# Convolution and first norm of a vision tower one image further ahead

### What is the reference?

```python
h = tok(x)                      # (8, 256, 256): gray, two 3x3 Scharr filters, (|e0| + |e1|) / 2
h = h + block(layernorm(h))     # 16 heads of 16, rope, causal window of 125, residual; then 256->1024->256 with gelu
h = h + moe(layernorm(h))       # 16 experts of width 128, top 4 per token, and one shared expert
...
def block(x):                   # x = layernorm(h), one image of 256 tokens at a time
    n = layernorm(x) * n1w + n1b
    Q, K, V = rope(n @ wq.T), rope(n @ wk.T), n @ wv.T
    a = softmax(Q @ K.T / 4 + mask) @ V
    x = x + (a @ wo.T) * ls1
    n2 = layernorm(x) * n2w + n2b
    return x + (gelu(n2 @ w1.T + b1) @ w2.T + b2) * ls2
```

### What does the change do?

Image `i+2` is convolved in step `i`, one filter in unit 5 and one in unit 6, where step `i` convolved image `i+1` in unit 0. The sum of edges of image `i+2` stands in unit 8 of VectorE, its inverse root and first norm in unit 10. Step `i` starts with the turn of image `i+1`'s first norm (unit 0), the output projection of image `i-1` is in unit 1, the q/k projection in unit 2, the V projection in unit 4, rope in 3 and 4, statistics in 3, the second norm in 5, the tokens in 6. Image 1 is convolved ahead of step 0, step 6 convolves nothing, and the waits that guard `Fb` follow the new order.

```diff
...
 NG = 4
+TURN_AT, OUT_AT, QK_AT, V_AT, CONV_AT, HIGH_AT = 0, 1, 2, 4, (5, 6), (5, 6)
+ROPE_AT, STATS_AT, NORM2_AT, TOKENS_AT, EDGE_AT, ROOT_AT = (3, 4), 3, 5, 6, 8, 10
...
-            def conv(m, v):
-                pe.wait_ge(sem["gray_ready"], m + 1)
-                w(pe, sem["qkT_act"], 4 * m)
-                w(pe, sem["qkT_dve"], 4 * m)
-                for f in range(2):
-                    for dx in range(3):
-                        for n, (left, right) in enumerate(((0, 0), (0, 1), (1, 0))):
-                            pe.matmul(Fb[f][:], bands[:, left, f, dx], gray[:, v, right, :, dx:dx + D],
-                                      start=(dx == 0 and n == 0), stop=False)
-                    if f == 0:
-                        pe.wait_ge(halo_loaded[v], 24 * NT * (m - v) + 48 * NT)
-                    for t in range(NT):
-                        mm = pe.matmul(Fb[f][:, t * D:t * D + D], halo_band[:, 1, f, t],
-                                       halo[:, v, t],
-                                       start=False, stop=(t == NT - 1))
-                    mm.then_inc(sem["conv_done"], 1)
+            def conv(m, v, f):
+                if f == 0:
+                    pe.wait_ge(sem["gray_ready"], m + 1)
+                    w(pe, sem["rope_terms"], 6 * m)
+                else:
+                    w(pe, sem["v_ready"], 2 * m)
+                for dx in range(3):
+                    for n, (left, right) in enumerate(((0, 0), (0, 1), (1, 0))):
+                        pe.matmul(Fb[f][:], bands[:, left, f, dx], gray[:, v, right, :, dx:dx + D],
+                                  start=(dx == 0 and n == 0), stop=False)
+                if f == 0:
+                    pe.wait_ge(halo_loaded[v], 24 * NT * (m - v) + 48 * NT)
+                for t in range(NT):
+                    mm = pe.matmul(Fb[f][:, t * D:t * D + D], halo_band[:, 1, f, t], halo[:, v, t],
+                                   start=False, stop=(t == NT - 1))
+                mm.then_inc(sem["conv_done"], 1)
 
             def turn(dst, src):
 
...
 
             def norm_turn(m):
                 pe.wait_ge(sem["xhat_ready"], NT * (m + 1))
+                w(pe, sem["qkT_dve"], 4 * m)
                 turn(Fb[0], xhat).then_inc(sem["xT_done"], 1)
 
             def project_qk(m, t):
...
                 pe.wait_ge(sem["rope_terms"], 6 * m + 3)
                 project(Fb[1], hT, wv).then_inc(sem["v_done"], 1)
 
-            def turn_qk(m, n):
+            def turn_qk(m, n, ahead):
 
                 t, qk, half = n // 4, n // 2 % 2, n % 2
                 pe.wait_ge(sem["rope_low"], 4 * m + 2 * t + qk + 1)
                 if n == 0:
                     pe.wait_ge(sem["v_ready"], 2 * (m + 1))
+                    if ahead:
+                        pe.wait_ge(sem["abs_ready"], 2 * (m + 1) + 2)
                 if n == 1:
                     pe.wait_ge(sem["rope_terms"], 6 * m + 6)
                     w(pe, sem["h2_ready"], KC * (m - 1))
...
                                       qks[:, t, qk, heads].rearrange("p h a d -> p (h a d)").bitcast(F32), idf[:])
                 mm.then_inc(sem["qkT_done"], 1)
 
-            def project_out(l, front):
+            def project_out(l):
 
                 pe.wait_ge(sem["ao_ready"], 2 * (l + 1))
                 pe.wait_ge(sem["wo_scaled"], 1)
-                if front:
-                    pe.wait_ge(sem["abs_ready"], 2 * (l + 3))
                 project(Fb[1], aoT, wo).then_inc(sem["wo_done"], 1)
 
-            def norm2_turn(l, front):
+            def norm2_turn(l, front, ahead):
                 pe.wait_ge(sem["xhat2_ready"], NT * (l + 1))
                 if front:
                     pe.wait_ge(sem["rope_terms"], 6 * (l + 3))
+                if ahead:
+                    pe.wait_ge(sem["abs_ready"], 2 * (l + 3) + 1)
                 turn(Fb[0], xhat).then_inc(sem["x2T_done"], 1)
 
             def scores(i, u, n):
...
                     pe.wait_ge(sem["raw_saved"], f)
                 hidden_column(0, f, Fb[1][:])
 
-            def step(i, u, front, tail):
+            def step(i, u, front, tail, ahead):
                 for n in range(UNITS):
                     if n + 2 < UNITS:
                         scores(i, u, n + 2)
-                    if front and n == 4:
+                    turn_probs(i, n)
+                    if front and n == TURN_AT:
                         norm_turn(i + 1)
-                    turn_probs(i, n)
                     if n == 4:
                         attend(i, u, 0)
                     if not front and n in RAW_SLOTS:
                         raw_column(RAW_SLOTS.index(n))
-                    if front and n == 0:
-                        conv(i + 1, 1 - u)
-                    if tail and n == 2:
-                        project_out(i - 1, front)
-                    if front and n == 4:
+                    if tail and n == OUT_AT:
+                        project_out(i - 1)
+                    if front and n == QK_AT:
                         project_qk(i + 1, 0)
                         project_qk(i + 1, 1)
-                    if front and n == 5:
+                    if front and n == V_AT:
                         project_v(i + 1)
+                    if ahead and n in CONV_AT:
+                        conv(i + 2, u, CONV_AT.index(n))
                     if tail and n == 7:
-                        norm2_turn(i - 1, front)
+                        norm2_turn(i - 1, front, ahead)
                     if front and n >= 8:
-                        turn_qk(i + 1, 2 * (n - 8))
-                        turn_qk(i + 1, 2 * (n - 8) + 1)
+                        turn_qk(i + 1, 2 * (n - 8), ahead)
+                        turn_qk(i + 1, 2 * (n - 8) + 1, ahead)
                     if n in (7, 10):
                         attend(i, u, n // 3 - 1)
                 if front:
...
                     scores(i + 1, 1 - u, 1)
 
             pe.wait_ge(sem["band_ready"], 3)
-            conv(0, 0)
+            conv(0, 0, 0)
+            conv(0, 0, 1)
             pe.wait_ge(sem["const_a"], 16 * len(first_constants))
             norm_turn(0)
             project_qk(0, 0)
             project_qk(0, 1)
             project_v(0)
+            conv(1, 1, 0)
+            conv(1, 1, 1)
             for n in range(8):
-                turn_qk(0, n)
+                turn_qk(0, n, True)
             scores(0, 0, 0)
             scores(0, 0, 1)
             pe.wait_ge(sem["const_b"], 16 * len(later_constants))
-            step(0, 0, True, False)
-            with pe.Fori(0, (NIMG - 2) // 2) as j:
-                step(2 * j + 1, 1, True, True)
-                step(2 * j + 2, 0, True, True)
-            step(NIMG - 1, 1, False, True)
+            step(0, 0, True, False, True)
+            with pe.Fori(0, (NIMG - 4) // 2) as j:
+                step(2 * j + 1, 1, True, True, True)
+                step(2 * j + 2, 0, True, True, True)
+            step(NIMG - 3, 1, True, True, True)
+            step(NIMG - 2, 0, True, True, False)
+            step(NIMG - 1, 1, False, True, False)
 
 
             def hidden_layer(b, columns):
...
 
 
             pe.wait_ge(sem["raw_saved"], FC)
-            project_out(NIMG - 1, False)
+            project_out(NIMG - 1)
             pe.wait_ge(sem["w2_low"], 1)
             pe.wait_ge(sem["pT_copied"], UNITS * NIMG)
             output_layer(0, range(FC))
-            norm2_turn(NIMG - 1, False)
+            norm2_turn(NIMG - 1, False, False)
             def rank(b):
                 pe.wait_ge(sem["masked"], b + 1)
                 pe.matmul(ranks[:, 0:BT], earlier[:], mask[:], start=True, stop=False, skip_group_check=True)
...
 
         @block.scalar
         def _(act):
-            def edges(m):
-                w(act, sem["h_ready"], m)
-                for f in range(2):
-                    act.wait_ge(sem["conv_done"], 2 * m + f + 1)
-                    act.activation(edge[:, f], Fb[f][:].rearrange("p (t d) -> p t d", t=NT), ACT.Abs,
-                                   scale=0.5).then_inc(sem["abs_ready"], 1)
+            def edges(m, f):
+                if f == 0:
+                    w(act, sem["h_ready"], m)
+                act.wait_ge(sem["conv_done"], 2 * m + f + 1)
+                act.activation(edge[:, f], Fb[f][:].rearrange("p (t d) -> p t d", t=NT), ACT.Abs,
+                               scale=0.5).then_inc(sem["abs_ready"], 1)
 
             def gray_high(i, u):
                 act.wait_ge(sem["gray_part"], 5 * i)
...
                         act.activation(w2high[:], w2[:], ACT.Identity).then_inc(sem["w2_high"], 1)
                     if not front and n in RAW_SLOTS:
                         raw_copy(RAW_SLOTS.index(n))
-                    if front and n == 0:
-                        edges(i + 1)
+                    if front and n == TURN_AT:
+                        norm_copy(i + 1)
                     if gray_next and n == GRAY_AT:
                         gray_high(i + 2, u)
```

(55 more changed lines are left out.)

### Where does the old version spend its time?

The page is one execution under the profiler, slowest core; times in us unless marked ns, Lnnn a source line. Parts: engine busy times, 40 slices in busy tenths (PEclk is TensorE's granted clock), DMA queues, the critical chain, the costliest instruction groups (busy, mean ns, idle before and its releaser), DMA issues.

```text
span 703.7 us, 13474 instructions
## 1 busy us (share of the span) xinstructions
PE 608.3 (86%) x3883; PEld 469.0 (67%) x3883; DVE 478.6 (68%) x1167; ACT 376.7 (54%) x1015; POOL 338.8 (48%) x316
## 2 busy tenths in 40 slices
PE   1478988989899898998997979889799999999892
PEld 0355665746657566575665968778579999987772
DVE  4446768679686896869874647575885555448885
ACT  3144545546455374554757567672555666544553
POOL 3471442715436263312364655747752333337773
PEclk9788999989999899899999999999999999999996
DMA  3310807135080440714001203415234555423443
GB/s 114 89 46 25 269 1 251 44 124 170 1 289 2 161 130 1 246 45 149 0 1 29 86 0 114 139 62 182 105 106 143 178 171 180 146 73 113 128 130 110
DMA packets 58925, 76.61 MB, mean 109 GB/s; under 512 B 7016, under 2 KB 50936, under 8 KB 58616
## 3 DMA queue, kind: packets, MB, share of 16 engines
q1 hardware_dynamic: 51192, 54.98, 25.0%
q0 software_dynamic: 7680, 20.98, 8.7%
HBM read 31.75 MB, written 44.04 MB: 108 GB/s over the span
## 4 chain that ended last, share of the span: by engine, by line
PE 42%; DVE 27%; ACT 11%; issue 10%; POOL 5%; DMA 3%; DVEq 0%; SPq 0%; ACTq 0%; POOLq 0%
PE bank L591 18%; PE bank L601 5%; POOL picked L577 5%; PE bank L635 4%; PE bank L699 4%; ACT prob L1051 3%; DVE root L1306 3%; PE bank L715 3%; DVE negmax L1393 2%; DVE root L1309 2%; PE bank L904 2%; PE bank L656 2%; DVE root L1311 2%; DVE pT L1399 2%; DMA picked<-xs,index 2%
## 5 line engine op out<-in xcount | busy, mean ns | idle before, releaser
L1051 ACT ACTIVATE prob<-bank,negmax 128x128 f32<-128x128 f32 (+1 forms) x256 | 105.0, 426 | 65.1 <-DVE negmax L1393 64.9
L699 PE MATMUL bank<-idf,prob 128*128 128x128 f32 x384 | 64.8, 293 | 14.7 <-ACT prob L1051 14.7
L1399 DVE COPY pT<-bank 128x512 f32<-128x512 f32 x96 | 65.5, 682 | 12.5 <-PE bank L699 12.5
L1393 DVE TENSOR_REDUCE negmax<-bank 128x2 f32<-128x512 f32 (+1 forms) x96 | 64.7, 680 | 3.8 <-PE bank L690 3.1
L570 POOL DMA_DIRECT2D xs<-tile_y x64 | 34.7, 541 | 67.2 <-issue 67.2
L553 POOL DMA_INDIRECT xs<-XR,index x48 | 48.4, 1009 | 30.1 <-DVE index L1587 16.4
L699 PEld LDWEIGHTS bank<-idf,prob 128*128 128x128 f32 x384 | 42.0, 144 | 28.6 <-ACT prob L1051 19.3
L450 POOL TENSOR_TENSOR qkr<-rcos,rsin 128x512 f32<-128x512 f32 x16 | 20.3, 1270 | 84.5 <-DVE rsin L1359 84.5
L690 PEld LDWEIGHTS bank<-QKT 64*128 64x128 f32 x256 | 35.4, 185 | 32.6 <-issue 32.6
L577 POOL DMA_INDIRECT picked<-xs,index x48 | 48.3, 1007 | 16.8 <-issue 15.0
L1051 ACT ACTIVATION_READ_ACCUMULATOR prob<-bank,negmax 128x1 f32 x256 | 54.0, 211 | 0.0
(11 more groups left out here) (206 smaller groups left out, 1657.6 us busy)
## 6 DMA issues: line engine op xcount, KB each, us to landing
xs<-pattern SPq DMA_DIRECT2D x6, 4224.0 KB, 14.7
xt<-xs SPq DMA_DIRECT2D x64, 128.0 KB, 2.2
xs<-tile_y POOLq DMA_DIRECT2D x64, 128.0 KB, 2.2
staged<-in_expertsT SPq DMA_DIRECT2D x17, 384.0 KB, 3.9
xin<-in_x SPq DMA_DIRECT2D x24, 256.0 KB, 7.1
result<-Hb SPq DMA_DIRECT2D x16, 128.0 KB, 2.0
xs<-pattern SPq DMA_DIRECT2D x1, 1280.0 KB, 11.2
w<-in_w1T SPq DMA_DIRECT2D x1, 1024.0 KB, 4.9
```

The lines of the kernel that those rows point to most:

```text
L699: mm = pe.transpose(TP[n % 2][:, q * P:q * P + P], prob[:, n % 2, q * P:q * P + P], idf[:])
L1051: a = act.activation(prob[:, n % 2, h * keys:h * keys + keys], S[k][:, h * keys:h * keys + keys], ACT.Exp, bias=negmax[:, u, n, h:h + 1], ...
L1393: dve.tensor_reduce(negmax[:, u, n, 0:heads], S[k][:].rearrange("p (h k) -> p h k", h=heads), AX.X, ALU.max, negate=True).then_inc(sem["ne ...
L1399: dve.tensor_copy(pT[:, n // 3 % 2, 4 * (n % 3):4 * (n % 3) + 4], TP[n % 2][:].rearrange("p (q k) -> p q k", q=4)).then_inc(sem["pT_copied ...
```

### How fast was the old version?

| | |
|---|---|
| median of 3 runs | 700.99 us (699.24 to 704.71) |
| the profiled execution | 706.0 us, span 703.7 us |
| mean granted TensorE clock | 0.948 of full speed |
| PE busy | 608.3 us (86%) |
| VectorE (DVE) busy | 478.6 us (68%) |
| ScalarE (ACT) busy | 376.7 us (54%) |
| GpSimd (POOL) busy | 338.8 us (48%) |
| copy of turned probabilities, L1399 | x96, 682 ns each |
| convolution, L601 | x144, 414 ns each |
| q/k projection, L635 | x64, 766 ns each |

### Did it help?

Slower: a run takes 10.1% more time than it did.

The kernel got slower: 775.27 us (median of 4 runs, 772.99 to 778.77) beside 702.85 us for the kernel before on the same chip, a ratio of 1.1007, 95% interval 1.0957 to 1.1056. The forecast was 691 us, between 672 and 711.

The account below looks back on a forecast made before the run. TensorE was taken to bound each step. From 701 us, 1.5 us gained in each of seven steps (10.5) and 6 in the last, less 7 lost ahead of step 0, gave about 691 us, range 672 to 711.

Parts of the forecast that it names:

- The wait ahead of the turn of the first norm, 1.50 us, goes: Early in each step: TensorE's 1.50 us stand before the turn of the first norm is taken away.
- the stretch at 0.67 and 0.50 of full clock, 3.3 us a step: Behind that early wait: 8 us at lowered clock hold about 3.3 us less work, which a step can give back.
- The series between two copies costs TensorE 1.5 to 2 us a step: At the step's end: the root series between two copies of turned queries makes a new wait, about 1.5 to 2 us.
- The q/k projection behind the residual waits 1.4 us: Front of the step: the first q/k projection needs the bank freed by a copy and the residual, 0.68 us each, 1.4 us.
- The convolution off the path gives time: Early in the step: taking convolution and series off the path can give back 1.5 + 3.3 = 4.8 us a step.
- Ahead of step 0, 7 us: Ahead of step 0: image 1's convolution partly fills a 2.68 us wait, costing 2 us; VectorE's series costs about 5.
- Step 6, without a convolution, gives 6 us: Last of the seven steps: no convolution ahead and no series, so about 6 us more is gained.
- The way to the other side: Step's end: series stalls TensorE over 2 us, clock loss stays, some 2 us a step, about 712 us; slower outcome's chance 0.23.

### Why was the prediction wrong?

The main cause of the loss is the place of the root series. It went to the end of the step, where VectorE works without a break and where TensorE needs a copy of VectorE's in each unit. With the convolution an image ahead in both, moving the edge sum and the series from the start of a step to the end of the step before took the kernel from 718.8 to 771.2 us: 52.4 us, 9.2 of them ahead of the first step (the normalization of the tokens moved with them, from unit 9 to 6, and was not taken apart). The kernel as changed takes 775.3, the kernel before about 703. The loss has two halves: 37.7 us more of idle time on TensorE, and 32.4 us because the same products ran longer, with the mean granted clock at 0.901 for 0.948. On the idle side the waits for the copies of turned queries and keys grew from 1.3 to 33.3 us. That the clock's half hangs on the idle half is shown by products whose result nobody uses: ten of them in the idle stretch of each step's end made the changed kernel 29.0 us faster (746.3 us), and its own products took 22.5 us less.

Point by point:

- *The wait ahead of the turn of the first norm, 1.50 us, goes.* Right: in the changed kernel that turn has no wait in any of the seven steps.
- *With it goes the stretch at 0.67 and 0.50 of full clock, 3.3 us a step.* This step failed in its second half. The link between wait and clock is real: five unused products in the 1.5 us wait of the kernel before kept its clock up in that stretch (mean 0.948 to 0.973) and made it 1.35% faster, 694.6 us. Its size was too large: 3.3 us was read in one step and reckoned as if all of the stretch were on the path, and with the wait filled in all seven steps 11.1 us came back, 1.6 us a step. And the low stretch went where the idle time went. Behind the new wait at the end of one step 20 us ran at a clock of 0.50 to 0.73 and, reckoned in the same way, held 8.0 us less of work than at full clock.
- *The series between two copies costs TensorE 1.5 to 2 us a step.* This is the step that failed most. The last turn of keys waited 3.7 to 4.7 us in each of the six steps, 3.9 us on average, and the edge sum with its statistics in unit 8, for which the prediction had no term, cost 0.7 to 2.0 us at an earlier turn; with the short waits between, 33.3 us in six steps, 5.6 us each. The prediction gave its 1.5 to 2 us without a working. In the step read, the series held VectorE for 5.05 us from its first operation to the copy behind it; TensorE had 2.1 us of products in hand when it began, stood from 305.47 us, and went on at 309.28 us, when the copy was done: 3.81 us. The length could be read ahead, in the kernel before:

```profile
230.04 0.16 DVE L1330 TENSOR_SCALAR vars<-mv 128x2 f32<-128x2 f32 x1
...
231.69 1.17 DVE L1306 SCALAR_TENSOR_TENSOR root<-vars,root 128x4 f32<-128x4 f32 x1
...
233.93 0.68 DVE L1393 TENSOR_REDUCE negmax<-bank 128x2 f32<-128x512 f32 x1
```

  There the same series took 3.89 us: operations of 0.16 us that start 0.20 us apart, as the program makes each wait for the one before, and one of 1.17 us. VectorE was also busy 3.83 of 4 us where the series went, so it had no gap to go into. New was that more of its operations ran long, up to 1.3 us: 2.2 us in the step read, where it had been 1.0 us.
- *The q/k projection behind the residual waits 1.4 us.* Right: 1.48 us. What it costs by itself was not measured: with the series late in both, the new order of the front (7.4 us of this wait, 6.5 us ahead of the turn of the second norm) and the old one (12.8 us ahead of the convolution) differ by 4.1 us in the whole kernel.
- *The convolution off the path gives time.* Wrong, as far as the convolution alone goes. With it an image ahead, and the series and the order of the front where they were, the kernel takes 718.8 us, 1.65% more than before. The 4.65 us in which VectorE waited for the edges were not TensorE's loss: TensorE was convolving. Without that work there, TensorE got to the turn of the first norm before the series was done (13.0 us of waits in all for 9.5), and in mid-step the convolution waited 2.4 us for a bank that rope frees (12.0 us in five steps). Ahead of step 0 it put 3.6 us (first turn of probabilities at 55.80 us for 52.17).
- *Ahead of step 0, 7 us.* 11.7 us. The convolution did not fill the wait of 2.68 us: 2.56 us of wait were still there behind it, as ScalarE's program takes the edges of image 1 ahead of its part of rope for image 0, which the turns of queries and keys need: they start at 47.46 us for 42.60. The edge sum and series added 6.0 us ahead of the first row maximum, and TensorE stood 6.72 us.
- *Step 6, without a convolution, gives 6 us.* It gave none: steps 6 and 7 took 6.6 us more. Step 6 began at half clock like those before it, and without a convolution to do TensorE came to the turn of the second norm before VectorE had made it. It waited 5.38 us there (at 399.41 us), where it waited 1.2 to 1.4 us in the steps with one.

The way to the other side that the prediction named was the right one, the series stalling TensorE with the clock falling behind it, but it was priced at 2 us a step, 712 us. (A step of the kernel before took 42.6 us on average, not the 43.6 that the prediction starts from; no term uses it.) By the prediction's own other terms 2 us a step would give 714 to 716 us. It was 8.3 us a step (50.1 us in six steps): the waits for the copies of turned queries and keys took 5.6 us, where it had assumed over 2, and the low stretch was longer, not the same.

Three more runs bear on the size. Without the Newton iterations of the first norms, at about 14 us of small operations in all, the kernel takes 732.3 us (one run), 43 us less. With the same work but the copies ahead of the series, 747.5 us. So the order counts, not only the work; and the 27.8 us that order gave are far less than the whole, as the series then holds up the copy of probabilities. What is not settled: how the 56.5 us between the convolution alone ahead and the full change split beyond series (52.4) and the rest (4.1, about the width of the runs), and why the low clock costs 8.0 us behind one step's end and 3.5 us behind the one before it (0.67 and 0.64 in 10 us), after waits of 3.8 us both. Nor was the unit that the tokens are in tried by itself.

### What carries over to other kernels?

Before a serial chain of small operations is moved off a path, look at who waits for that engine at the new place: its whole length, from first start to the end of the last, less only what the partner still has in hand (here 2.1 us), goes onto the path if the engine is already full and the partner needs the result behind the chain. An engine's idle time at the old place is no loss if its partner works through it. And where TensorE alternates between idle and dense stretches, price a new wait with the slower products behind it, here nearly as much again (32.4 us beside 37.7 us).

### What did the runs show of the hardware?

- **The clock follows short, partly idle stretches.** In the kernel before, 4 us with TensorE busy 1.46 us, no single wait over 1.5 us, were followed by a granted clock of 0.50; with 1.25 us of unused products in it the clock stayed at 1.00, and the kernel was faster with more work. It is not so after every such stretch: in the kernel with those unused products TensorE was busy 1.48 us between 370 and 374 us, with a wait of 2.76 us, and the 4 us behind it were granted 1.00. What tells the two apart is not shown. The Trainium skill ("TensorE: Matmul & The Clock Gate", section "What's actually happening") says that the gate has two levels, 1.2 and 2.4 GHz, and that it is set by how busy the engine has lately been. The traces agree: the clock is at 0.50 or 1.00 where a stretch lies within one level.
- **Small operations of VectorE took up to 1.2 us while GpSimd worked.** In the series shown four operations took 1.12, 0.54, 0.46 and 1.27 us where their like take 0.17, 0.16, 0.16 and 0.73 us: 2.2 us more. GpSimd ran without a break from 303.46 us, beside them:

```profile
303.46 1.30 POOL L478 TENSOR_TENSOR XTlow<-h,XT 128x512 f32 x1 [11.45 <-ACT XT L1045]
304.73 4.53 POOL L438 TENSOR_SCALAR xin<-xin 128x512 f32<-128x512 f32 x3
```

  In the kernel before GpSimd had been idle for 6.82 us when it ran one operation beside the series. The only slow operation of that series, 1.17 us from 231.69 us, began and ended with it:

```profile
231.66 1.18 POOL L444 TENSOR_TENSOR gray<-xin,gray 128x512 fp32r<-128x512 f32 x1 [6.82 <-ACT gray L1000]
```

  Over the whole kernel the 200 operations of the inverse roots took 72.6 us after the change and 60.2 before. The Trainium skill ("SBUF — State Buffer", section "Who interferes with whom") says that VectorE and GpSimd share a pair of ports that one instruction holds to its end while the other waits. It concerns VectorE's instructions with two SBUF inputs, beside one of GpSimd that reads SBUF, and some of VectorE's with one. The overlaps in time agree; no run here took GpSimd's work away, so this part is argued and not shown.
